# Hop one of a graph kernel without carried rows: the boundary sums added behind it, and the chain from sums to u two slots longer

## The chip, the cores and the metric

The kernel runs on one core of one Trainium2 chip. The metric is the device time of one execution in microseconds (us), the median of several. TensorE is called PE, VectorE DVE, ScalarE ACT, GpSimd POOL and SyncE SP, as in the profile; PEld is PE's weight load.

## The reference

`x` has 100,000 rows (nodes) of 256 float32. There are 25,000 edges `src -> dst` with a weight, sorted by `dst`. One hop takes `c'[n]` = the sum over the edges with `dst == n` of `weight * c[src]`. With `c0 = x` the reference makes three hops and multiplies the four tables by four 256 x 256 blocks of one shared weight:

```
c1 = spmm(x);  c2 = spmm(c1);  c3 = spmm(c2)
y  = concat(x, c1, c2, c3) @ W + bias
out = layernorm(x + y)            # over the 256 columns, eps 1e-5
```

Most nodes have no incoming edge, and their row needs `x @ W0` and the norm alone.

## The kernel before, in words

**Dense work.** The 100,000 rows are 195 units of 512 rows (128 partitions x 4 rows) and a tail. A unit is loaded by SP, turned on PE (four transposes of 128x128 for each half of a unit, a *pair*), copied to SBUF by ACT, multiplied by `W0` on PE (two passes for each 128x256 product, since the type is float32), taken out of PSUM by DVE with the bias (`copy_y`, into `y_ring`), measured (`bn_stats`), normalised by ACT and stored. A fixed number of units is dealt to every step of the sparse work, so that all engines run through one order written out by hand.

**Hop one (steps A).** The edges are cut into 197 tiles of 127 edges, and 3 empty ones fill them up to 200; 25 steps of 8 tiles (*slots* q = 0 to 7). In each step there are two dense units, four pairs. For a tile, POOL gathers the 127 source rows of `x` into rows 1 to 127 of `rows_in`; row 0 holds what was summed for the same destination in the tile before. DVE makes a 128x128 selection matrix from the keys (`select`), and PE multiplies selection and rows (`sum_first`): row r of the result is the sum of the edges of r's node. Row 0 of a result is what the next tile carries: ACT copies that row (1x256) from PSUM into row 0 of the next `rows_in` (`carry_into`, L1238), and the next `sum_first` waits for it.

**From sums to u.** Two tiles share a PSUM bank. ACT copies the sums of two tiles out (`copy_sums`, L1257), PE turns them (`turn_c1`, four transposes, L1542), ACT copies those (`copy_c1T`, L1264), PE multiplies them by `W1` into one bank, `ps_u[1]` (`multiply_u`, one call for each of the two tiles, L1554), and DVE takes that bank out (`copy_u`, L2046 and L2048). SP stores the sums to `c1_rows` and u to `u_rows`. There is only one such bank: the first `multiply_u` of a pair of tiles, `r == 0`, waits until `copy_u` of the pair before has ended (`until(pe, u_copied, 2 * j)`).

The order around this in a slot e = 8a + q is written out for each engine:

- PE: in an odd slot `multiply_u(e-4)` first; then the dense products of the slot; one small product that counts places (q = 1); `sum_first(e)`; in an even slot `multiply_u(e-4)` and `turn_c1`; two small products (`put_in_place`) from q = 4 on.
- DVE: selection of tile e + 2; in an odd slot `copy_u` and then `copy_y`; `match_tail`; two marks of places (q = 3 to 6); in an odd slot the measures of the pair, and with q = 1 and 5 also the end of a unit; then, in steps 0 to 4, parts of tables that later stages need.
- ACT: `carry_into`, `copy_sums` (even) or `copy_c1T` (odd), the dense copies and norms, and a sign count (`count_tiles`).
- POOL: sixteen indirect gathers a step: eight of `x` and eight of a table of keys.

**After hop one.** Ten list steps with one dense unit each: the last matches, a few products that number the edges whose source has a row of c1, and then, on POOL, 44 gathers of list entries. Hop two (steps B) gathers rows of `c1_rows` with POOL (`gather_b`), hop three (C) follows, and D adds the sparse rows of y to the dense ones and normalises them again.

Of the kernel before, what the change touches and what calls it, by code (L numbers as in the profile page):

```python
def gnn_program(nc, x, src, dst, edge_weight, weight, bias, out):
# [117 lines left out]
    c1_dram = nc.dram_tensor("c1_rows", (REAL * P, D), f32).ap()  # L119
# [12 lines left out]
    with ctx:  # L132
# [124 lines left out]
        scatter_idx = sb("scatter_idx", [P, G], i32)  # L257
        pointers = [sb(f"pointers{k}", [P, Q], i32) for k in range(2)]
# [66 lines left out]
        carry_mark = [tails_found[:, k, :] for k in range(Q)]  # L325
        vz_out = [t[:, :, :].rearrange("p (k h) d -> p k h d", h=2) for t in (u_out, sums)]
# [30 lines left out]
        x_loaded = sems("x_loaded", RING)  # L357
        xT_psum = sem("xT_psum")
# [55 lines left out]
        pointers_taken = own2_back  # L414

# [132 lines left out]
        def _(sp):  # L548
# [119 lines left out]
            for l in range(1, LIST_ALL):  # L668
                if l == 2:

                    for k in range(Q):
                        q = (AHEAD0 + k) % Q
                        sp.wait_ge(tailx_in[q], 16)
                        sp.dma_start(ahead_dram[k * P:(k + 1) * P, :], rows_in[q][:, :]).then_inc(rows_ready, 16)
                if l == LIST0 - 1:
                    sp.wait_ge(listed_copied, A_STEPS)
                    sp.dma_start(list_dram.rearrange("(p t) f -> p (t f)", p=P),
                                 listed[:, :, :].rearrange("p t f -> p (t f)")).then_inc(tables_stored, 16)
                if l < LIST_ALL - 1:
                    store_and_load(list_step(l))  # L680
# [175 lines left out]
        def _(pool):  # L856
# [117 lines left out]


# [15 lines left out]
            limit(REAL * P)  # L991
            for q in range(Q):
                gather_b(q, 0, A_STEPS + 1 if q == 0 else None, TILES, c1_dram)
            pool.wait_ge(pointers_stored, 16 * 15)
            limit(REAL * P)
            for b in range(B_STEPS):
                e = TILES + Q * b
                for q in range(Q):
                    if b + 1 < B_STEPS or q < G:
                        gather_b(q, (b + 1) % 3, A_STEPS + b + 2 if q == 0 else None, e + q + 1, c1_dram)  # L1000
                    point(q, b % 2, b % 3)
            pool.wait_ge(summed, TILES + Q * B_STEPS)
            limit(REAL * P)
            with pool.Fori(FIRST_GROUPS, n_groups) as g:
                e = TILES + G * g
                pool.wait_ge(gather_staged, A_STEPS + B_STEPS + 1 + G * (g - FIRST_GROUPS))
                limit(REAL * P)
                for q in range(G):
                    point(q, B_STEPS % 2, B_STEPS % 3)
                for q in range(G):  # L1010
                    gather_b(q, B_STEPS % 3, A_STEPS + B_STEPS + 1 + G * (g - FIRST_GROUPS) + q + 1, e + q + 1, c1_dram)
# [145 lines left out]
        def _(act):  # L1157
# [73 lines left out]
            def carry_into(e, row, last_row, gathers, first=False, tiles=1):  # L1231

                act.wait_ge(gathered[row], gathers)
                if first:
                    act.copy(rows_in[row][0:1, :], zeros[0:1, 0:D]).then_inc(carry_ready, 1)
                else:
                    act.wait_ge(summed, e)
                    act.copy(rows_in[row][0:1, :], last_row).then_inc(carry_ready, tiles)  # L1238
# [63 lines left out]

            for l in range(LIST_ALL):
                for q in range(Q):
                    dense_slot(list_step(l), q)

# [127 lines left out]
        def _(pe):  # L1434
# [92 lines left out]
            def sum_first(e, q):  # L1527
# [40 lines left out]

            def step_a(a, dense, place):
                if isinstance(a, int) and a == 3:  # L1570
                    pe.wait_ge(tables_ready, 1)
                for q in range(Q):
                    e = Q * a + q
                    if q % 2 == 1 and e >= G:
                        multiply_u(e - G)
                    dense_slot(dense, q)
                    if q == 1 and a >= 3:
                        count_places(a - 3)
                    if e < REAL:
                        sum_first(e, q)  # L1580
                    if q % 2 == 0 and e >= G:
                        multiply_u(e - G)
                    if q % 2 == 0 and e > 0:
                        turn_c1(e // 2 - 1)
                    if isinstance(a, int) and a == 0 and q == Q - 2:
                        pe.wait_ge(own_ready, 1)
                        turn_lists([[own_r[:, h, :] for h in range(2)]], lists_turned)
                    if isinstance(a, int) and a == 1 and q == Q - 2:
                        pe.wait_ge(own_ready, 2)
                        pe.matmul(ps_list[:, SLOTS:2 * SLOTS], ones[0:1, :], later[:, :], start=True, stop=True).then_inc(spread, 1)  # L1590
                    if q >= G and (not isinstance(a, int) or a >= 3):
                        for k in (2 * (q - G), 2 * (q - G) + 1):
                            put_in_place(a - 3, k, place)
# [4 lines left out]
            for l in range(LIST_ALL):  # L1598
                for q in range(Q):
                    dense_slot(list_step(l), q)  # L1600
                    if l == 0 and q == 0:
                        multiply_u(REAL - 1)
                    if l < LIST0 - 1:
                        if q == 1:
                            count_places(A_STEPS + l - 3)
                        if q >= G:
                            for k in (2 * (q - G), 2 * (q - G) + 1):
                                put_in_place(A_STEPS + l - 3, k, (A_STEPS + l - 3) % 3)
                    if l == LIST0 - 1 and q == 0:
                        pe.wait_ge(active_ready, A_STEPS)  # L1610
# [27 lines left out]
            pe.wait_ge(listed_ready, 1)  # L1638
            turn_lists([[t[:, h * P:(h + 1) * P] for h in range(2)] for t in (key_in2, own2_f)], listed_turned)
# [35 lines left out]
            def sum_tile(n, k):  # L1675
                pe.wait_ge(sel_ready, C_TILE + n + 1)
                pe.wait_ge(carry_ready, TILES + n + 1)
# [114 lines left out]
        def _(dve):  # L1792
# [6 lines left out]
            dve.memset(w_l[:, :, 1:P], 0.0)  # L1799
            dve.memset(w_l[:, :, 0:1], 1.0).then_inc(blank, 1)  # L1800
# [120 lines left out]
            def find_own(q):  # L1921
# [14 lines left out]
                if q == 5:  # L1936
                    dve.memset(later[:, :], float(ABSENT)).then_inc(own_ready, 1)

# [14 lines left out]
            def join_own():  # L1953
                dve.wait_ge(spread, 2)
                after(dve.tensor_tensor(own[:, :], own_T[:, :], ps_list[:, SLOTS:2 * SLOTS], ALU.min), own_chain, steps_done)

# [164 lines left out]
            def step_a(a, dense, place):  # L2121
                last = isinstance(a, int) and a == A_STEPS - 1

                for q in range(Q):
# [12 lines left out]
                    if q % 2 == 1 and e >= 5:  # L2137
                        copy_u((e - 5) // 2, (q - 5) % Q, 16 * (a if q >= 5 else a - 1))
# [12 lines left out]
                    if isinstance(a, int) and a == 2 and q < 3:  # L2151
                        if q == 0:
                            join_own()
                        fix_parts(q + 5)
                    if isinstance(a, int) and a == 3:
# [108 lines left out]
            for q in range(Q):  # L2264
                if q == 1:
                    copy_u(REAL // 2, Q - G, 16 * (A_STEPS - 1))
# [7 lines left out]
                dense_measure(dense, q)  # L2274
            rows_found(a - 2, (a - 2) % 3)
# [112 lines left out]
            def take_step(b):  # L2388

                for half in range(2):  # L2390
                    dve.wait_ge(pointers_in[2 * (b % 2) + half], 16 * G * (b // 2) + 16 * G)
# [25 lines left out]
            for b in range(B_STEPS):  # L2417
                for q in range(Q):
# [19 lines left out]
                    if b == 2 and q == 5:  # L2438
                        dve.wait_ge(spread, 3)
# [5 lines left out]
            with dve.Fori(FIRST_GROUPS, n_groups) as g:  # L2445
# [5 lines left out]
                dve.wait_ge(pointers_in[2 * (B_STEPS % 2)], 16 * G * (g - FIRST_GROUPS + B_STEPS // 2) + 16 * G)  # L2451
# [365 lines left out]
```

## Time and profile before

| | us |
|---|---|
| median of 3 runs | 1543.07 (1543.0 to 1545.3) |
| profiled execution, its own time | 1542.94 |
| its span | 1541.2 |
| PE busy | 1403.0 (91%) |
| DVE busy | 1236.3 (80%) |
| POOL busy | 1070.0 (69%) |
| ACT busy | 1042.7 (68%) |

The span runs from the first to the last instruction; what the profile times of an execution is therefore 1.7 us shorter than the execution's own time. Hop one lies from about 28 to 560 us, the list steps to about 664, hop two to about 803, hop three and D behind it.

### The profile page before, as it was taken

How to read it: one execution, taken by the hardware profiler on the slowest of the kernel's cores; microseconds unless marked ns; L12 is line 12 of the kernel's file. 1: busy time of each engine (PE TensorE's matmuls, PEld its weight loads, DVE VectorE, ACT ScalarE, POOL GpSimd, SP SyncE). 2: the span in 40 equal slices, each digit the busy share in tenths (PEclk: the TensorE clock that was granted, in tenths of full speed). 3: DMA queues.
4: the chain of work that ended last, by engine and by line, in shares of the span. 5: the costliest groups of instructions: out<-in, count | busy, mean ns of one | idle time of the engine just before them, and what ended most of it. 6: DMA issues, size and time to landing. Idle time of an engine off the chain costs nothing.

```text
span 1541.2 us, 30681 instructions
## 1 busy us (share of the span) xinstructions
PE 1403.0 (91%) x7904; PEld 1183.0 (77%) x7904; DVE 1236.3 (80%) x5056; ACT 1042.7 (68%) x2542; POOL 1070.0 (69%) x1046
## 2 busy tenths in 40 slices
PE   7999999999999997679998998888889888888994
PEld 5888888888888875468887877767767776677883
DVE  6877777777777777975547998868999999999774
ACT  4777777777777752343336777756777878787775
POOL 4577777777777754747755777773777777777774
PEclk9999999999999998899999999989999999999997
DMA  7888888888888875366749999989999999999863
GB/s 242 281 270 269 277 282 276 276 272 279 279 271 278 267 226 179 99 194 221 223 147 304 319 328 315 282 237 315 302 338 329 334 325 336 336 328 330 304 225 114
DMA packets 220182, 416.51 MB, mean 270 GB/s; under 512 B 31220, under 2 KB 143341, under 8 KB 220010
## 3 DMA queue, kind: packets, MB, share of 16 engines
q1 hardware_dynamic: 170390, 316.80, 60.7%
q0 software_dynamic: 48624, 97.04, 22.5%
q8 instruction: 66, 1.08, 0.3%
q10 hardware_dynamic: 996, 0.72, 0.2%
q14 instruction: 106, 0.87, 0.2%
HBM read 227.02 MB, written 199.86 MB: 277 GB/s over the span
## 4 chain that ended last, share of the span: by engine, by line
PE 51%; DVE 28%; issue 8%; DMA 6%; ACT 2%; DVEq 0%; POOL 0%; SPq 0%; POOLq 0%; ACTq 0%
PE ps_y L1458 18%; PE ps_u L1554 10%; DVE stats L1822 7%; DVE y_ring L1816 7%; PE ps_sum L1532 5%; PE ps_u L1505 5%; PE ps_xT L1447 4%; DVE sums L2682 3%; PE ps_u L1542 3%; DMA rows_in<-z_list_rows,gather_idx 2%; PE ps_sum L1496 1%; DVE cstats L2687 1%; DMA listed<-u_rows 1%; DVE mean_var L1831 1%; DVE rstd L1827 1%
## 5 line engine op out<-in xcount | busy, mean ns | idle before, releaser
L1458 PE MATMUL ps_y<-w_sb,xT 128*128 128x256 f32 x2704 | 703.0, 388 | 26.9 <-DVE y_ring L1816 14.1
L1458 PEld LDWEIGHTS ps_y<-w_sb,xT 128*128 128x128 f32 x2704 | 485.7, 193 | 93.1 <-ACT xT L1174 25.0
L1187 ACT ACTIVATE o_ring<-y_ring,shift,rstd 128x256 f32<-128x256 f32 (+1 forms) x782 | 422.0, 590 | 0.0
L1816 DVE TENSOR_TENSOR y_ring<-ps_y,bias 128x512 f32<-128x512 f32 x391 | 268.5, 687 | 82.9 <-PE ps_y L1458 70.3
L1822 DVE BATCH_NORM_STATS2 stats<-y_ring 128x6 f32<-128x256 f32 (+1 forms) x782 | 291.1, 414 | 4.5
L905 POOL DMA_INDIRECT rows_in<-in_x,gather_idx x200 | 201.3, 1006 | 85.5 <-issue 64.1
L905 POOL DMA_INDIRECT tails_found<-tail_keys,table_idx x200 | 200.6, 1003 | 81.0 <-issue 58.1
L909 POOL DMA_INDIRECT out_rows<-u_out,early_node x173 | 178.8, 1034 | 66.0 <-issue 42.7
L905 POOL DMA_INDIRECT rows_in<-out_rows,early_node x160 | 165.6, 1035 | 78.3 <-issue 45.0
L1447 PE MATMUL ps_xT<-ident,x_ring 128*128 128x128 f32 (+1 forms) x1244 | 193.1, 279 | 24.6 <-ACT xT L1174 18.3
L1174 ACT COPY xT<-ps_xT 128x512 f32<-128x512 f32 x284 | 162.4, 572 | 69.6 <-PE ps_xT L1447 68.3
L1554 PE MATMUL ps_u<-w_sb,cT 128*128 128x256 f32 x788 | 206.2, 384 | 0.0
L1447 PEld LDWEIGHTS ps_xT<-ident,x_ring 128*128 128x128 f32 (+1 forms) x1244 | 151.7, 143 | 56.9 <-ACT xT L1174 16.7
L1554 PEld LDWEIGHTS ps_u<-w_sb,cT 128*128 128x128 f32 x788 | 141.8, 190 | 15.8 <-issue 0.5
L1238 ACT COPY rows_in<-ps_sum 1x256 f32<-1x256 f32 x218 | 76.8, 352 | 82.4 <-PE ps_sum L1532 64.9
L2046 DVE COPY u_out<-ps_u 128x512 f32<-128x512 f32 x80 | 55.3, 691 | 92.3 <-PE ps_u L1554 51.7
L1178 ACT ACTIVATE std_all<-mean_var,eps 128x4 f32<-128x4 f32 x196 | 58.4, 298 | 97.8 <-DVE mean_var L1831 94.2
L1532 PE MATMUL ps_sum<-rows_in,sels 128*128 128x256 f32 x394 | 119.6, 385 | 3.2 <-ACT rows_in L1238 1.8
L1458 PE MATMUL ps_y<-w_sb,zeros 128*128 128x256 f32 x424 | 113.4, 387 | 6.5 <-ACT zeros L1174 5.1
L1381 ACT ACTIVATE u_out<-sums,cshift,crstd 128x256 f32<-128x256 f32 x173 | 101.6, 590 | 0.0
L1226 ACT ACTIVATE sign_out<-first_keys,source_key 128x197 bf16<-128x197 f32 x200 | 90.6, 453 | 0.0
L1035 POOL DMA_INDIRECT u_rows<-u_out,scatter_idx x44 | 70.5, 1601 | 29.0 <-issue 12.0
(355 smaller groups left out, 2224.0 us busy)
## 6 DMA issues: line engine op xcount, KB each, us to landing
x_ring<-in_x SPq DMA_DIRECT2D x195, 512.0 KB
out_rows<-o_ring SPq DMA_DIRECT2D x195, 512.0 KB, 4.0
c_rows<-sums SPq DMA_DIRECT2D x49, 512.0 KB
u_rows<-u_out SPq DMA_DIRECT2D x49, 512.0 KB
keys_bc<-u_rows SPq DMA_DIRECT2D x21, 512.0 KB, 6.8
listed<-u_rows SPq DMA_DIRECT2D x14, 512.0 KB, 9.6
u_out<-v_list_rows SPq DMA_DIRECT2D x44, 128.0 KB, 4.3
tails_found<-u_rows SPq DMA_DIRECT2D x11, 512.0 KB, 7.4
```

The lines of the kernel that those rows point to most:

```text
L905: pool.indirect_dma_start(dest, None, table, bass.IndirectOffsetOnAxis(ap=index, axis=0), bounds_check=bound, oob_is_err=False).then_inc(s ...
L909: pool.indirect_dma_start(table, bass.IndirectOffsetOnAxis(ap=index, axis=0), source, None, bounds_check=bound, oob_is_err=False).then_inc ...
L1174: act.copy(view[0], view[1]).then_inc(xT_copied, 1)
L1187: last = act.activation(o_ring[slot][0:rows, r * D:(r + 1) * D], y_ring[k][0:rows, r * D:(r + 1) * D], ACT.Identity, bias=shift[k][0:rows, ...
L1226: last = act.activation(sign_out[q][:, 0:KEYED], first_keys[:, :], ACT.Sign, scale=-1.0, bias=source_key[:, bass.ds(Q * a + q, 1)], accum_ ...
L1381: act.activation(co[q], cy[q], ACT.Identity, bias=cshift[half][:, k:k + 1], scale=crstd[half][:, k:k + 1]).then_inc(cnormed, 1)
L1447: last = pe.transpose(bank[:, q * P:q * P + rows], x_ring[slot][0:rows, at:at + P], ident[0:rows, 0:rows])
L1458: last = pe.matmul(ps_y[p % 2][0:rows, r * D:(r + 1) * D], columns_of(p)[0][:, q * P:q * P + rows], w_sb[:, c, :], start=c == 0, stop=c == ...
L1532: pe.matmul(ps_sum[e // 2 % 2][:, e % 2 * D:(e % 2 + 1) * D], sel[q % G][:, :], rows_in[q][:, :], start=True, stop=True).then_inc(summed, ...
L1554: last = pe.matmul(ps_u[1][:, r * D:(r + 1) * D], cT[j % 2][:, at:at + P], w_sb[:, KC + c, :], start=c == 0, stop=c == KC - 1)
L1816: dve.tensor_tensor(y_ring[k][0:rows, half * 2 * D:(half + 1) * 2 * D], ps_y[half][0:rows, :], bias2[0:rows, :], ALU.add).then_inc(y_copie ...
L1822: last = dve.bn_stats(stats[k][0:rows, r, :], y_ring[k][0:rows, r * D:(r + 1) * D])
```

## The change

Hop one's tiles no longer take a row over. Row 0 of `rows_in` gets weight 0, `carry_into` is gone from hop one, and `sum_first` waits for the gather itself. What a node's sum lacks, because its edges lie in two or more tiles, is added behind hop one: in step 2, DVE marks for every pair of tiles whether the earlier one's last key is the later one's first run (`find_same_keys`); in list step 2, SP loads the first row of each tile's sums back from `c1_rows`, PE multiplies it by those marks (`carries`), ACT copies the result, and POOL adds it to rows of `c1_rows` with two accumulating scatters; in list steps 4 to 6 the same carries are turned, multiplied by `W1`, copied and added to `u_rows` by two more scatters ahead of hop two's first gathers.

The chain from sums to u is moved two slots back: `multiply_u(e-6)` in place of `multiply_u(e-4)`, `turn_c1` in the odd slots behind `sum_first` in place of the even ones, `copy_sums` behind ACT's dense work, `copy_c1T` a pair of tiles later, and `copy_u` a pair later and at the very end of DVE's odd slot in place of ahead of `copy_y`.

```diff
@@ SP, list step 2
+                    for half in range(2):
+                        sp.wait_ge(halves_stored[half], 16 * A_STEPS)
+                    for half in range(2):
+                        sp.wait_ge(u_stored[half], 16 * A_STEPS)
+                    for h, n in enumerate((P, REAL - P)):
+                        sp.dma_start(first_carries[h][0:n, :],
+                                     c1_dram[h * P * P:(h * P + n) * P, :].rearrange("(t c) d -> t c d", c=P)[:, 0, :]).then_inc(first_carries_loaded, 16)
@@ POOL, ahead of the list gathers
+            def add_carries(table, rows, half):
+                for h in range(2):
+                    pool.reg_add(bound, nought, CROWS + SLOTS - 1)
+                    pool.indirect_dma_start(table, bass.IndirectOffsetOnAxis(ap=carried_to[:, h:h + 1], axis=0), rows[:, h, :], None,
+                                            bounds_check=bound, oob_is_err=True, compute_op=ALU.add).then_inc(carries_added[2 * half + h], 16)
+            pool.wait_ge(carries_copied, 4 + 1)
+            add_carries(c1_dram[:, :], carries, 0)
@@ POOL, ahead of hop two's first gathers
+            pool.wait_ge(carries_copied, 4 + 3)
+            add_carries(u_dram[0:CROWS + SLOTS, :], u_carries, 1)
+            for h in range(2):
+                pool.wait_ge(carries_added[h], 16)
@@ ACT, step_a
-                    if e < REAL:
-                        carry_into(e, q, ps_sum[(e - 1) // 2 % 2][0:1, (q + 1) % 2 * D:((q + 1) % 2 + 1) * D], 16 * a + 16, e == 0,
-                                   tiles_counted(e))
+                    if q % 2 == 1 and e >= 5:
+                        copy_c1T((e - 5) // 2)
+                    dense_slot(dense, q)
                     if q % 2 == 0 and e > 0:
                         copy_sums(e // 2 - 1, (q - 2) % Q, 16 * (a if q > 0 else a - 1))
-                    if q % 2 == 1 and e > 2:
-                        copy_c1T(e // 2 - 1)
-                    dense_slot(dense, q)
                     count_tiles(a, q)
@@ PE, sum_first
-                pe.wait_ge(carry_ready, e + 1)
+                pe.wait_ge(gathered[q], gathers)
@@ PE, step_a
-                    if q % 2 == 1 and e >= G:
-                        multiply_u(e - G)
+                    if q % 2 == 1 and e >= G + 2:
+                        multiply_u(e - G - 2)
                     dense_slot(dense, q)
...
-                    if q % 2 == 0 and e >= G:
-                        multiply_u(e - G)
-                    if q % 2 == 0 and e > 0:
-                        turn_c1(e // 2 - 1)
+                    if q % 2 == 0 and e >= G + 2:
+                        multiply_u(e - G - 2)
+                    if q % 2 == 1 and e >= 3:
+                        turn_c1((e - 3) // 2)
@@ PE, list steps 2, 4 and 5
+                    if l == 2 and q == 4:
+                        pe.wait_ge(first_carries_loaded, 16 + 32)
+                        pe.wait_ge(sum_copied, TILES)
+                        pe.matmul(ps_sum[0][:, 0:D], same_key[0][:, 0:P], first_carries[0], start=True, stop=True)
+                        pe.matmul(ps_sum[0][:, D:2 * D], same_key[0][:, P:SLOTS], first_carries[0], start=True, stop=False)
+                        pe.matmul(ps_sum[0][:, D:2 * D], same_key[1][0:REAL - P, P:SLOTS], first_carries[1][0:REAL - P, :],
+                                  start=False, stop=True).then_inc(carries_psum, 1)
+                    if l == LIST0 and q == 4:
...
+                                last = pe.transpose(ps_u[0][:, at:at + P], carries[:, h, c * P:(c + 1) * P], ident[:, :])
+                        last.then_inc(carries_psum, 1)
+                    if l == LIST0 + 1 and q == 4:
...
+                                last = pe.matmul(ps_u[1][:, h * D:(h + 1) * D], carriesT[:, at:at + P], w_sb[:, KC + c, :],
+                                                 start=c == 0, stop=c == KC - 1)
+                        last.then_inc(carries_psum, 1)
@@ DVE, step 2, q = 7
+            def find_same_keys():
+                dve.wait_ge(spread, 3)
+                for h in range(2):
+                    dve.memset(same_key[h][:, 0:1], 0.0)
+                    dve.scalar_tensor_tensor(out=same_key[h][:, 1:SLOTS], in0=ps_list[:, 1:SLOTS], scalar=dst_f[:, h, P - 1:P],
+                                             in1=upto_tile[:, h, 0:SLOTS - 1], op0=ALU.is_equal, op1=ALU.mult)
@@ DVE, step_a
-                    if q % 2 == 1 and e >= 5:
-                        copy_u((e - 5) // 2, (q - 5) % Q, 16 * (a if q >= 5 else a - 1))
                     dense_copy(dense, q)
...
+                    if q % 2 == 1 and e >= 7:
+                        copy_u((e - 7) // 2, (q - 7) % Q, 16 * (a if q >= 7 else a - 1))
@@ DVE, list step 0
-                if q == 1:
-                    copy_u(REAL // 2, Q - G, 16 * (A_STEPS - 1))
...
+                if q in (1, 3):
+                    copy_u((TILES + q - 7) // 2, (q - 7) % Q, 16 * (A_STEPS - 1))
```

The last `copy_u` and three `multiply_u` of hop one fall into list step 0, where there was one of each; SP's `store_u` waits for each copy as before, with the stores of sums and the loads of keys behind it in SP's order. The rest of the diff (spare rows of `c1_rows`, counts on shared semaphores, one memset for two) follows from this.

## Rows read from the trace of the kernel before

**Rows 1.** Windows of core 0: stretch, its length, busy us (instructions) by engine, PEclk, DMA, GB/s.
```profile
280.00:400.00 120.00, 120.00 (x685) 105.69 (x684) 87.31 (x390) 92.39 (x261) 90.09 (x90) 1.00 0.89 279
560.00:600.00 40.00, 32.49 (x163) 23.66 (x161) 28.94 (x166) 13.04 (x29) 17.60 (x19) 0.87 0.71 227
1200.00:1400.00 200.00, 177.58 (x1115) 142.96 (x1114) 197.87 (x749) 157.11 (x349) 151.28 (x147) 1.00 0.97 331
50.45:74.16 23.71, 23.56 (x125) 19.91 (x124) 22.62 (x63) 17.52 (x49) 15.01 (x15) 1.00 0.83 263
116.10:137.55 21.45, 21.45 (x124) 18.88 (x123) 17.21 (x75) 16.38 (x46) 16.58 (x17) 1.00 0.90 277
309.14:330.59 21.45, 21.45 (x124) 18.88 (x123) 15.70 (x71) 16.37 (x46) 15.12 (x16) 1.00 0.88 277
```
**Rows 2.** Timeline of PE in step 13: start, us, engine, line, out<-in, count.
```profile
311.33 1.03 PE L1554 MATMUL ps_u<-w_sb,cT 128*128 128x256 f32 x4
...
316.52 1.03 PE L1554 MATMUL ps_u<-w_sb,cT 128*128 128x256 f32 x4
317.39 0.60 PE L1542 MATMUL ps_u<-ident,sums 128*128 128x128 f32 x4
317.82 0.20 PE L1566 MATMUL ps_list<-record,to_places 128*128 128x9 bf16 x2
...
318.82 1.03 PE L1458 MATMUL ps_y<-w_sb,xT 128*128 128x256 f32 x4
```
**Rows 3.** Timeline of DVE in the same stretch; in brackets idle time and releaser.
```profile
303.86 0.69 DVE L1816 TENSOR_TENSOR y_ring<-ps_y,bias 128x512 f32<-128x512 f32 x1
...
305.40 0.17 DVE L2062 COPY record<-fixed_parts 128x56 bf16<-128x56 bf16 x1
...
309.14 0.69 DVE L1816 TENSOR_TENSOR y_ring<-ps_y,bias 128x512 f32<-128x512 f32 x1
...
311.20 0.34 DVE L2035 TENSOR_SCALAR sels<-keys_bc,segment_in,w 128x128 f32<-128x128 uint8 x1
...
314.56 0.69 DVE L1816 TENSOR_TENSOR y_ring<-ps_y,bias 128x512 f32<-128x512 f32 x1
...
316.42 0.33 DVE L2035 TENSOR_SCALAR sels<-keys_bc,segment_in,w 128x128 f32<-128x128 uint8 x1
...
319.08 0.69 DVE L2046 COPY u_out<-ps_u 128x512 f32<-128x512 f32 x1 [1.48 <-issue]
319.89 0.69 DVE L1816 TENSOR_TENSOR y_ring<-ps_y,bias 128x512 f32<-128x512 f32 x1
...
322.27 0.38 DVE L2035 TENSOR_SCALAR sels<-keys_bc,segment_in,w 128x128 f32<-128x128 uint8 x1
```
**Rows 4.** Timeline of PE and DVE in list step 3.
```profile
593.68 0.48 DVE L2307 TENSOR_SCALAR totals_bc<-ones,totals 128x128 f32<-128x128 f32 x2
...
594.22 1.13 PE L1626 MATMUL ps_u<-upto_tile,totals_bc 128*128 128x256 f32 x4 [0.30 <-DVE totals_bc L2307]
595.18 0.95 PE L1630 MATMUL ps_sum<-totals,upto_tile 128*128 128x1 f32 x8
```
**Rows 5.** Timeline of DVE in step 1.
```profile
55.65 0.69 DVE L1816 TENSOR_TENSOR y_ring<-ps_y,bias 128x512 f32<-128x512 f32 x1
...
59.76 0.44 DVE L2035 TENSOR_SCALAR sels<-keys_bc,segment_in,w 128x128 f32<-128x128 uint8 x1
```
**Rows 6.** Timeline of PE in step 0.
```profile
29.88 0.67 PE L1532 MATMUL ps_sum<-rows_in,sels 128*128 128x256 f32 x2 [0.62 <-ACT rows_in L1238]
...
33.98 0.67 PE L1532 MATMUL ps_sum<-rows_in,sels 128*128 128x256 f32 x2 [0.40 <-ACT rows_in L1238]
```
**Rows 7.** Timeline of POOL behind hop one.
```profile
599.88 1.04 POOL L905 DMA_INDIRECT entries<-listed_edges,list_idx  x1 [15.36 <-DVE list_idx L2183]
...
664.95 1.00 POOL L905 DMA_INDIRECT rows_in<-c_rows,gather_idx  x1 [7.04 <-issue]
```
**Rows 8.** Groups of the page: line, engine, op, count | busy us, mean ns | idle, releaser.
```profile
L1035 POOL DMA_INDIRECT u_rows<-u_out,scatter_idx x44 | 70.5, 1601 | 29.0 <-issue 12.0
```

More of the change, by code:

```diff
@@ L325, in gnn_program @@
         carry_mark = [tails_found[:, k, :] for k in range(Q)]
+        first_carries = [u_out[:, k, :] for k in range(2)]
+        carries = u_out[:, 4:6, :]
+        carriesT = cT[0]
+        u_carries = u_out[:, 6:8, :]
+        same_key = (own_T, late_f)
         vz_out = [t[:, :, :].rearrange("p (k h) d -> p k h d", h=2) for t in (u_out, sums)]
@@ L991, in _ @@
             limit(REAL * P)
+            for half in range(2):
+                pool.wait_ge(u_stored[half], 16 * A_STEPS)
+                limit(REAL * P)
+            pool.wait_ge(carries_copied, 4 + 3)
+            add_carries(u_dram[0:CROWS + SLOTS, :], u_carries, 1)
+            for h in range(2):
+                pool.wait_ge(carries_added[h], 16)
+                limit(REAL * P)
             for q in range(Q):
-                gather_b(q, 0, A_STEPS + 1 if q == 0 else None, TILES, c1_dram)
+                gather_b(q, 0, A_STEPS + 1 if q == 0 else None, TILES, c1_rows)
             pool.wait_ge(pointers_stored, 16 * 15)
             limit(REAL * P)
+            for h in range(2):
+                pool.wait_ge(carries_added[2 + h], 16)
+                limit(REAL * P)
             for b in range(B_STEPS):
@@ L1229, in count_tiles, with carry_into @@
                     last.then_inc(signs_ready, 1)
-            def carry_into(e, row, last_row, gathers, first=False, tiles=1):
+            def carry_into(e, row, last_row, gathers, first=False):
                 act.wait_ge(gathered[row], gathers)
@@ L1237, in carry_into @@
                     act.wait_ge(summed, e)
-                    act.copy(rows_in[row][0:1, :], last_row).then_inc(carry_ready, tiles)
+                    act.copy(rows_in[row][0:1, :], last_row).then_inc(carry_ready, 1)
             def copy_vz(e, k, turn):
@@ L1289, in step_a, with copy_carries @@
                     e = Q * a + q
-                    if e < REAL:
-                        carry_into(e, q, ps_sum[(e - 1) // 2 % 2][0:1, (q + 1) % 2 * D:((q + 1) % 2 + 1) * D], 16 * a + 16, e == 0,
-                                   tiles_counted(e))
+                    if q % 2 == 1 and e >= 5:
+                        copy_c1T((e - 5) // 2)
+                    dense_slot(dense, q)
                     if q % 2 == 0 and e > 0:
                         copy_sums(e // 2 - 1, (q - 2) % Q, 16 * (a if q > 0 else a - 1))
-                    if q % 2 == 1 and e > 2:
-                        copy_c1T(e // 2 - 1)
-                    dense_slot(dense, q)
                     count_tiles(a, q)
             each_a_step(step_a)
+            def copy_carries(n, dest, bank):
+                act.wait_ge(carries_psum, 2 + n)
+                act.copy(dest, bank[:, :]).then_inc(carries_copied, 1)
             for l in range(LIST_ALL):
                 for q in range(Q):
+                    if l == 0 and q == 1:
+                        copy_c1T(REAL // 2)
                     dense_slot(list_step(l), q)
+                    if l == 2 and q == 5:
+                        copy_carries(1, carries.rearrange("p k d -> p (k d)"), ps_sum[0])
+                    if l == LIST0 + 1 and q == 0:
+                        copy_carries(2, carriesT[:, :], ps_u[0])
+                    if l == LIST0 + 2 and q == 0:
+                        copy_carries(3, u_carries.rearrange("p k d -> p (k d)"), ps_u[1])
             dense_step(bridge_b)
@@ L1524, in _, with sum_first @@
                 dense_slot(first_step, q)
-            def sum_first(e, q):
+            def sum_first(e, q, gathers):
                 pe.wait_ge(sel_ready, e + 1)
-                pe.wait_ge(carry_ready, e + 1)
+                pe.wait_ge(gathered[q], gathers)
                 if e % 2 == 0:
@@ L1590, in step_a @@
                         pe.matmul(ps_list[:, SLOTS:2 * SLOTS], ones[0:1, :], later[:, :], start=True, stop=True).then_inc(spread, 1)
+                    if isinstance(a, int) and a == 2 and q == G:
+                        pe.wait_ge(tables_ready, 1)
+                        pe.matmul(ps_list[:, 0:SLOTS], ones[0:1, :], key_in[0:1, :], start=True, stop=True).then_inc(spread, 1)
                     if q >= G and (not isinstance(a, int) or a >= 3):
@@ L1599, in _ @@
                 for q in range(Q):
+                    if l == 0 and q == 1:
+                        multiply_u(TILES + q - G - 2)
                     dense_slot(list_step(l), q)
-                    if l == 0 and q == 0:
-                        multiply_u(REAL - 1)
+                    if l == 0 and q in (0, 2):
+                        multiply_u(TILES + q - G - 2)
                     if l < LIST0 - 1:
@@ L2154, in step_a @@
                         fix_parts(q + 5)
+                    if isinstance(a, int) and a == 2 and q == Q - 1:
+                        find_same_keys()
                     if isinstance(a, int) and a == 3:
```

45 lines of the change are left out of this document (35 added, 10 removed).

## The prediction

> **What bounds the kernel now.** The windows come first, since the edit lies almost wholly in hop one. There PE is busy 120.00 of 120.00 us at the full clock, with DVE at 87, ACT at 92 and POOL at 90 [rows 1]. PE being busy does not by itself mean that it works at its own pace, because ends of matmuls are modelled; so the timeline of PE is next. Its starts follow each other as the work does: a `multiply_u` takes 0.87 us to the next start (316.52 to 317.39), four transposes 0.43 us [rows 2], and no row of that stretch names a releaser. So PE's own work sets a step, 21.45 us for eight tiles and two dense units [rows 1], and the other engines wait for PE: DVE is busy 15.70 us of the 21.45 [rows 1], and its idle time stands ahead of `copy_u`, 1.48 us in one case [rows 3]. The handoff of the carried row ends last only in step 0, in two places, 0.62 and 0.40 us [rows 6]. Behind hop one, PE is busy 32.49 of 40 us [rows 1]; POOL idles 15.36 us ahead of the first list gather and 7.04 us ahead of hop two's first gather [rows 7].
>
> **The change part by part.**
>
> *No carry in hop one.* ACT loses 196 copies of one row. ACT does not bound this stage, so that is worth nothing there: PE covers it. What PE itself gets back is the two waits of step 0, 0.62 + 0.40 = 1.0 us [rows 6]; the waits of `sum_first` for the selection and the gather stay. Bounds 0 and 1.0; I take 1.0, as in step 0 nothing else is seen that would end at the same time.
>
> *The chain from sums to u.* The transposes and products are the same in number, so PE's work in a step is unchanged. What changes is a loop through one PSUM bank. `multiply_u` of a new pair waits for `copy_u` of the pair before, since there is only one `ps_u[1]`; PE runs its queue in order, so everything behind that product waits too: the dense products, the sums, and DVE's next `copy_y` with them. Before, DVE did `copy_u` as soon as the product had ended and only then `copy_y`, which left PE more than two us of slack. Now `copy_u` is the last thing in DVE's odd slot, behind `copy_y`, the match, two marks, the measures and the end of a unit.
>
> The loop, starting from `copy_y`. DVE's slot from the start of `copy_y` to where `copy_u` now stands is the distance from `y_ring` to the first instruction of the next slot [rows 3]: q = 1: 309.14 to 311.20, 2.06 us; q = 3: 314.56 to 316.42, 1.86; q = 5: 319.89 to 322.27, 2.38; q = 7: 303.86 to 305.40, 1.54. `copy_u` adds 0.69 [rows 3]. Then PE is let go: from the end of DVE's 593.68 + 0.48 to PE's start 594.22 is 0.06, and the first four passes behind a wait took 0.96 us in place of 0.87 [rows 4]; together I take 0.14. From the start of that first product to the next `copy_y` it is today 316.52 to 319.89, 3.37 us, or 311.33 to 314.56, 3.23 us, where no small products lie between [rows 2, 3]. `turn_c1` (317.39 to 317.82, 0.43 us [rows 2]) goes from inside that path to behind the next sum, so 2.94 and 2.80 us are left.
>
> So from one `copy_y` to the next the loop needs, against the distance of today (309.14, 314.56, 319.89 [rows 3], and 21.45 in all [rows 1]):
>
> - q 1 to 3: 2.06 + 0.69 + 0.14 + 2.80 = 5.69, today 5.42: 0.27 late
> - q 3 to 5: 1.86 + 0.69 + 0.14 + 2.94 = 5.63, today 5.33: 0.30 late
> - q 5 to 7: 2.38 + 0.69 + 0.14 + 2.94 = 6.15, today 5.42: 0.73 late
> - q 7 to 1: 1.54 + 0.69 + 0.14 + 2.80 = 5.17, today 5.28: in time
>
> PE stands 1.30 us longer in a step. Nothing takes that back: the order is in-line on both engines, and at the end of the loop DVE waits for `copy_y` again. For steps 5 to 24 this is 20 x 1.30 = 26.0 us. In step 24 two of the three empty tiles take 2 x 0.43 us of sums out of PE's time between the two ends of the loop, so that much more waiting shows: +0.9.
>
> Steps 0 to 4 have extra table work at the end of DVE's slots, and it now stands ahead of `copy_u`. In step 1 the slot of q = 3 is 55.65 to 59.76, 4.11 us in place of 1.86 [rows 5]. DVE is busy 22.62 us in that step against 15.70 [rows 1], 6.9 more; about three quarters of it lies in odd slots by the order in the code (an estimate), and PE's waiting grows by that: 1.3 + 5.2 = 6.5. Step 4 has 17.21 - 15.70 = 1.5 more [rows 1], three quarters of it 1.1; I take steps 2 to 4 like it, 3 x (1.3 + 1.1) = 7.2, which covers the marking of same keys in step 2 too. Step 0 has one such loop: 0.3.
>
> The end of hop one: two more products of 0.87 us and one more copy of 0.69 fall behind the last sum. The list chain runs through DVE's matches and POOL's look-ups, not through u, so it is not shifted by their whole length: bounds 0 and 1.7, I take 0.5, as PE and DVE are both not full there (32.49 and 28.94 of 40 us [rows 1]).
>
> Without the release and the stretch (0.14) the loops give 0.88 a step, so some 30 us in all in place of 41; with twice that 0.14 they give some 50. Both ends go into the range.
>
> *The carries.* SP's wait for the last stores and two small loads stand ahead of the `ahead` stores and the x loads of list step 2; x is loaded six units ahead, and the last u is copied one list step earlier. PE gets three products of 128x256, 3 x 0.43 = 1.3 us, in list step 2, where it waits for DVE anyway: bounds 0 and 1.3, I take 0.5. The transposes and products of list steps 4 and 5 (some 2.2 us of PE) and ACT's three copies lie beside POOL's 44 gathers back to back. The accumulating scatters: the nearest row is 1.60 us for one into `u_rows` [rows 8]; two of them, with 0.3 us of issue each, are 3.8 us. The first two fit into POOL's 15.36 us, the second two into its 7.04 us [rows 7]; behind them in POOL's queue stand the list gathers and hop two's gathers. Cost 0, or 7.6 us if neither cover holds.
>
> *SP in hop one.* `store_u` waits for each copy as before, now a pair later; the store of sums and the loads of keys stand behind it. The first keys of the next step are needed some two pairs of slots (10.8 us) after that copy, and no row shows DVE waiting for keys: 0.
>
> *The sum.* 26.0 + 0.9 + 6.5 + 7.2 + 0.3 + 0.5 + 0.5 - 1.0 = 40.9, on the profiled execution's own 1542.9 (median of the runs 1543.1, the same): 1583.8; I say 1583.
>
> One rule of the Trainium skill speaks for a worse end. PE is busy 177.58 of 200 us in a late stretch with the granted clock at 1.00, so idle time of a tenth, in short pieces, did not lower it; in hop one it would be about 6% [rows 1]. The Trainium skill's page "TensorE: Matmul & The Clock Gate" (section "A second HAM failure mode: psum-queue depth-cycling") tells of a kernel in which short idle times between groups of matmuls, from cycling through PSUM, made the clock go up and down; by it hop one could lose its full clock, and this case's late stretch does not bear that out.
>
> **The rivals.**
>
> *The copy is in time.* If `copy_u` ended within 2.48 us of `copy_y` (5.42 - 2.94), PE would never wait. For it: DVE idles 5.7 us in a step. Against: that idle time lies ahead of `copy_y`, which PE releases, and three of the four sums above are over 2.48 (2.75, 2.55, 3.07). Then only the small terms are left: 1542.9 - 1.0 + 1.0 = 1543, and with DVE free of its waits for u at the end of hop one perhaps 1539. This is the case on the other side.
>
> *Only the longest loop holds.* If DVE's slots are some 0.3 us shorter than the starts say, only q = 5 to 7 waits: 20 x 0.45 + 10 in the first steps: 1562.
>
> *The scatters are not hidden.* 7.6 us more: 1591.
>
> *The clock falls.* At the 0.87 of the list steps [rows 1] some 515 us of hop one would take 77 us more: 1660.
>
> **How the numbers follow.** Forecast 0.82 (own range 1572 to 1594, from the two ends of the release), scatters 0.05, longest loop alone 0.05, clock 0.02, in time 0.06, of which half is no change and half faster. A measurement of this kernel tells 0.2%, about 3 us, from no change. So faster 0.03, same 0.03, slower 0.94. The range 1567 to 1596 takes in the forecast's bounds and the scatters and leaves out the rest.
>
> **What would show it.** Right: in the timeline of hop one PE's `multiply_u` in even slots carries idle time released by DVE's `copy_u`, at q = 2, 4 and 6 and not at q = 0; DVE's `copy_u` no longer waits; a step takes 22.7 us; PE is busy about 94% there at clock 1.00; the wait of `sum_first` in step 0 for ACT is gone; POOL's gaps ahead of the first list gather and of hop two's first gather hold two scatters each. Wrong: a step of 21.4 us with PE's starts unbroken, waits of `turn_c1` or of sums for ACT or for gathers in place of those for DVE, or a list stage longer by more than 3 us.

## The result, and the profile after

The changed kernel takes 1590.69 us (median of 8 runs, 1586.11 to 1593.84) against 1543.04 us for the one before in the same session (8 runs, 1541.34 to 1546.72). The ratio is 1.0305 with a 95% interval of 1.029 to 1.0319: 47.7 us slower. The forecast was 1583, with a range of 1567 to 1596.

The groups of the profile's page show it first: `multiply_u` (L1605) waits for DVE's `copy_u` (L2142), and `copy_y` (L1898) waits for PE in return. (Line, engine, operation, count | busy, mean ns of one | idle before, releaser.)

```profile
L1898 DVE TENSOR_TENSOR y_ring<-ps_y,bias 128x512 f32<-128x512 f32 x391 | 268.5, 687 | 255.5 <-PE ps_y L1509 253.3
L1605 PE MATMUL ps_u<-w_sb,cT 128*128 128x256 f32 x788 | 201.2, 395 | 28.6 <-DVE u_out L2142 19.6
L1583 PE MATMUL ps_sum<-rows_in,sels 128*128 128x256 f32 x394 | 119.6, 385 | 1.0 <-DVE sels L2131 1.0
```

In the window of [rows 1] that had PE at 120.00 of 120.00, PE is now busy 115.22 at the same clock (the busy times stand in the order PE, PEld, DVE, ACT, POOL):

```profile
280.00:400.00 120.00, 115.22 (x638) 97.17 (x637) 79.89 (x363) 75.48 (x201) 83.54 (x84) 1.00 0.79 263
```

The timeline of DVE in a late step answers to [rows 3]. `copy_y` now idles for PE, and `copy_u` stands at the end of the slot with no wait in front of it:

```profile
312.32 0.69 DVE L1898 TENSOR_TENSOR y_ring<-ps_y,bias 128x512 f32<-128x512 f32 x1 [1.05 <-PE ps_y L1509]
...
314.38 0.68 DVE L2142 COPY u_out<-ps_u 128x512 f32<-128x512 f32 x1
...
318.08 0.69 DVE L1898 TENSOR_TENSOR y_ring<-ps_y,bias 128x512 f32<-128x512 f32 x1 [2.16 <-PE ps_y L1509]
...
319.94 0.67 DVE L2142 COPY u_out<-ps_u 128x512 f32<-128x512 f32 x1
...
323.77 0.69 DVE L1898 TENSOR_TENSOR y_ring<-ps_y,bias 128x512 f32<-128x512 f32 x1 [2.02 <-PE ps_y L1509]
...
326.15 0.68 DVE L2142 COPY u_out<-ps_u 128x512 f32<-128x512 f32 x1
...
329.99 0.69 DVE L1898 TENSOR_TENSOR y_ring<-ps_y,bias 128x512 f32<-128x512 f32 x1 [2.04 <-PE ps_y L1509]
```

The timeline of PE in the same step, against [rows 2]:

```profile
309.10 0.59 PE L1583 MATMUL ps_sum<-rows_in,sels 128*128 128x256 f32 x2
309.53 1.89 PE L1605 MATMUL ps_u<-w_sb,cT 128*128 128x256 f32 x8
311.25 1.03 PE L1509 MATMUL ps_y<-w_sb,xT 128*128 128x256 f32 x4
...
314.51 0.59 PE L1583 MATMUL ps_sum<-rows_in,sels 128*128 128x256 f32 x2
315.21 1.97 PE L1605 MATMUL ps_u<-w_sb,cT 128*128 128x256 f32 x8
317.01 1.03 PE L1509 MATMUL ps_y<-w_sb,xT 128*128 128x256 f32 x4
...
320.05 0.59 PE L1583 MATMUL ps_sum<-rows_in,sels 128*128 128x256 f32 x2
320.76 1.10 PE L1605 MATMUL ps_u<-w_sb,cT 128*128 128x256 f32 x4
...
325.82 0.59 PE L1583 MATMUL ps_sum<-rows_in,sels 128*128 128x256 f32 x2
326.98 1.10 PE L1605 MATMUL ps_u<-w_sb,cT 128*128 128x256 f32 x4 [0.56 <-DVE u_out L2142]
...
332.04 0.59 PE L1583 MATMUL ps_sum<-rows_in,sels 128*128 128x256 f32 x2
332.48 1.89 PE L1605 MATMUL ps_u<-w_sb,cT 128*128 128x256 f32 x8
```

Only one of these waits carries a releaser, since the modelled ends fill the short ones; the starts show all. Unhindered, a sum's start is 0.43 us before the next product's (309.10 to 309.53, and 0.44 at 332.04). By that the three products at 315.21, 320.76 and 326.98 start 0.27, 0.28 and 0.73 us late. Each starts 0.15 us after `copy_u` ends (314.38 + 0.68 = 315.06; 319.94 + 0.67 = 320.61; 326.15 + 0.68 = 326.83).

POOL's timeline behind hop one has both pairs of scatters in gaps, as [rows 7] offered them:

```profile
630.97 1.00 POOL L923 DMA_INDIRECT rows_in<-in_x,ahead_idx  x1 [0.30 <-issue]
638.39 1.61 POOL L983 DMA_INDIRECT c_rows<-u_out,carried_to  x1 [6.43 <-ACT u_out L1344]
640.30 1.57 POOL L983 DMA_INDIRECT c_rows<-u_out,carried_to  x1 [0.31 <-issue]
647.23 1.11 POOL L923 DMA_INDIRECT entries<-listed_edges,list_idx  x1 [5.36 <-DVE list_idx L2281]
...
705.57 1.60 POOL L983 DMA_INDIRECT u_rows<-u_out,carried_to  x1 [0.30 <-issue]
707.48 1.57 POOL L983 DMA_INDIRECT u_rows<-u_out,carried_to  x1 [0.31 <-issue]
712.06 1.08 POOL L923 DMA_INDIRECT rows_in<-c_rows,gather_idx  x1 [3.01 <-DVE gather_idx L1892]
```

To place the loss, take the `copy_y` of q = 1 as a step's mark. Of before they stand at 50.45, 74.16 and 137.55 [rows 1], and step 24's is the one row of before that was not shown yet:

```profile
545.08 0.69 DVE L1816 TENSOR_TENSOR y_ring<-ps_y,bias 128x512 f32<-128x512 f32 x1
```

Of after, the marks of steps 1, 2, 5 and 24:

```profile
47.25 0.69 DVE L1898 TENSOR_TENSOR y_ring<-ps_y,bias 128x512 f32<-128x512 f32 x1 [1.58 <-PE ps_y L1509]
...
79.95 0.68 DVE L1898 TENSOR_TENSOR y_ring<-ps_y,bias 128x512 f32<-128x512 f32 x1
...
151.37 0.69 DVE L1898 TENSOR_TENSOR y_ring<-ps_y,bias 128x512 f32<-128x512 f32 x1 [1.05 <-PE ps_y L1509]
...
587.73 0.69 DVE L1898 TENSOR_TENSOR y_ring<-ps_y,bias 128x512 f32<-128x512 f32 x1 [1.49 <-PE ps_y L1509]
```

| stretch | before | after | difference | predicted |
|---|---|---|---|---|
| start to step 1 | 50.45 | 47.25 | -3.2 | -0.7 |
| step 1 | 23.71 | 32.70 | +9.0 | +6.5 |
| steps 2 to 4 | 63.39 | 71.42 | +8.0 | +7.2 |
| steps 5 to 23 | 407.53 | 436.36 | +28.8 | +24.7 |
| step 24 to hop two's first gather | 119.87 | 124.33 | +4.5 | +3.2 |
| from there to the span's end | 876.25 | 876.84 | +0.6 | 0 |
| span | 1541.2 | 1588.9 | +47.7 | +40.9 |

### The profile page after: what moved, and what is told of

It reads as the page before. It is cut to its first block and busy times, and to the rows that moved or that the text cites. A ratio compares the mean times of both kernels' runs of the same rounds, so it can differ in the third digit from the quotient of the medians.

```text
span 1588.9 us, 30356 instructions
## 1 busy us (share of the span) xinstructions
PE 1426.1 (90%) x7924; PEld 1185.2 (75%) x7924; DVE 1229.3 (77%) x5062; ACT 992.0 (62%) x2348; POOL 1076.0 (68%) x1050
## 5 line engine op out<-in xcount | busy, mean ns | idle before, releaser
L1898 DVE TENSOR_TENSOR y_ring<-ps_y,bias 128x512 f32<-128x512 f32 x391 | 268.5, 687 | 255.5 <-PE ps_y L1509 253.3
L1605 PE MATMUL ps_u<-w_sb,cT 128*128 128x256 f32 x788 | 201.2, 395 | 28.6 <-DVE u_out L2142 19.6
L1605 PEld LDWEIGHTS ps_u<-w_sb,cT 128*128 128x128 f32 x788 | 140.6, 191 | 72.7 <-issue 55.9
L1267 ACT ACTIVATE sign_out<-first_keys,source_key 128x197 bf16<-128x197 f32 x200 | 93.2, 466 | 0.0
L1509 PEld LDWEIGHTS ps_y<-w_sb,zeros 128*128 128x128 f32 x424 | 72.5, 190 | 19.3 <-ACT zeros L1215 9.2
L1556 PE MATMUL ps_u<-w_sb,cT 128*128 128x256 f32 x352 | 82.9, 380 | 0.3 <-DVE cT L2507 0.3
```

The costliest lines, as they stand in the source:

```text
L1267: last = act.activation(sign_out[q][:, 0:KEYED], first_keys[:, :], ACT.Sign, scale=-1.0, bias=source_key[:, bass.ds(Q * a + q, 1)], accum_ ...
L1509: last = pe.matmul(ps_y[p % 2][0:rows, r * D:(r + 1) * D], columns_of(p)[0][:, q * P:q * P + rows], w_sb[:, c, :], start=c == 0, stop=c == ...
L1605: last = pe.matmul(ps_u[1][:, r * D:(r + 1) * D], cT[j % 2][:, at:at + P], w_sb[:, KC + c, :], start=c == 0, stop=c == KC - 1)
L1898: dve.tensor_tensor(y_ring[k][0:rows, half * 2 * D:(half + 1) * 2 * D], ps_y[half][0:rows, :], bias2[0:rows, :], ALU.add).then_inc(y_copie ...
```

## The experiments

The theory: `copy_u` at the end of DVE's slot makes PE's product, the next `copy_y` and with it the whole step late, and nothing else in the change matters. The rivals: the chain's lag of two slots, the moved ACT copies, or the added carries cost part of it.

**The copy put back ahead of `copy_y`**, all else as in the changed kernel:

```diff
@@ DVE, step_a
+                    if q % 2 == 1 and e >= 7:
+                        copy_u((e - 7) // 2, (q - 7) % Q, 16 * (a if q >= 7 else a - 1))
                     dense_copy(dense, q)
...
-                    if q % 2 == 1 and e >= 7:
-                        copy_u((e - 7) // 2, (q - 7) % Q, 16 * (a if q >= 7 else a - 1))
```

> The changed kernel with one thing put back: in the steps of hop one, copy_u of the same pair stands ahead of copy_y again and not at the end of DVE's odd slot; carries, scatters and the two-slot lag of products and transposes stay. Theory (one PSUM bank for u, and its copy behind DVE's whole slot, holds PE): PE no longer waits, a step is 21.45 us in place of 22.95, DVE idles for u again, and the time is 1542 to 1547 us. Rival A (the carries behind hop one, their products, loads and scatters, cost it): it stays at 1585 or more. Rival B (the lag itself, transposes in odd slots or sums copied late, costs it): it stays above 1575, with waits of PE for ACT.

Measured: 1544.52 us (1543.06 to 1548.68), ratio 1.0013 [1.0002, 1.0023]. The step is 21.45 us and PE is full again:

```profile
280.00:400.00 120.00, 120.00 (x680) 106.23 (x681) 87.83 (x389) 81.00 (x216) 89.92 (x90) 1.00 0.85 274
```

So 46 of the 47.7 us hang on the place of one copy. The same traces give a rough price for the lag and the carries: from the `copy_y` of q = 7 in step 23 to hop two's first gather it takes 127.06 us here, against 125.16 before and 125.66 with the carries' new way alone (below), so 1.4 us for emptying the longer chain (its drain) and 0.5 for the carries. These are single executions: the last kernel below, which has the lag too, takes 125.88.

**A memset of 128x256 ahead of each `copy_u`**, and the same memset behind it:

```diff
@@ DVE, step_a (ahead; in the other kernel the memset is the last line)
                     if q % 2 == 1 and e >= 7:
+                        dve.memset(idle_tile[:, :], 0.0)
                         copy_u((e - 7) // 2, (q - 7) % Q, 16 * (a if q >= 7 else a - 1))
```

> The changed kernel with a memset of 128x256 (0.27 us) put on DVE right ahead of each copy_u of hop one. Theory: the memset is inside the loop, so three loops of a step grow by 0.27 us each and the fourth, which has some 0.04 us to spare, by 0.23: 1.04 us a step in 20 steps and 1.1 in the first ones, some 25 us in all, 1612 to 1620 us. Rival (DVE's waits ahead of copy_y, some 2 us at a time, would absorb more work of DVE wherever it stands): no change, 1588 to 1593.

> The same memset of 0.27 us on DVE, right behind each copy_u of hop one. Theory: behind the copy DVE is outside the loop and idles 1 to 2 us before the next copy_y, so nothing changes: 1588 to 1594 us. Rival (DVE's amount of work is what counts, not its place): as much slower as with the memset ahead, some 25 us.

Measured: ahead 1613.24 us, ratio 1.0449 [1.0431, 1.0467], a step of 23.79; behind 1593.51 us, ratio 1.0321 [1.0304, 1.0338], a step of 22.95, as without it. The memset ahead, in DVE's timeline:

```profile
311.09 0.69 DVE L1899 TENSOR_TENSOR y_ring<-ps_y,bias 128x512 f32<-128x512 f32 x1 [2.05 <-PE ps_y L1510]
...
313.57 0.27 DVE L2257 MEMSET idle_tile<- 128x256 f32 x1
313.75 0.63 DVE L2143 COPY u_out<-ps_u 128x512 f32<-128x512 f32 x1
```

With the memset the copy starts 2.66 us behind `copy_y` (311.09 to 313.75), 0.28 later than the 2.38 without it (323.77 to 326.15 above), but it then takes 0.63 us in place of 0.68, so its end moves by 0.23. Three of the loops grow by 0.22 or 0.23 us and the fourth, which had a little to spare, by 0.17: 0.84 a step, not the 1.04 expected. What stands ahead of `copy_u` is paid in every loop; what stands behind it is free.

**The carries' new way alone**, with the chain from sums to u as before:

```diff
@@ PE, step_a (ACT's, DVE's and the first list step's places likewise as before)
-                    if q % 2 == 1 and e >= G + 2:
-                        multiply_u(e - G - 2)
+                    if q % 2 == 1 and e >= G:
+                        multiply_u(e - G)
...
-                    if q % 2 == 1 and e >= 3:
-                        turn_c1((e - 3) // 2)
+                    if q % 2 == 0 and e > 0:
+                        turn_c1(e // 2 - 1)
```

> The changed kernel with the whole chain from sums to u (copies, transposes, products, copy_u) put back to the slots of the kernel before; only the carries stay: none in hop one, their part added behind it. Theory: the two waits of PE in step 0 go (1.0 us), the products and scatters behind hop one cost 0 to 2 us, so 1541 to 1545 us. Rival A (the carries cost): 1560 or more. Rival C (hop one was paced by the handoff and only the chain hid that): 1535 or less.

Measured: 1543.25 us, ratio 1.0003 [0.9992, 1.0013], a step of 21.45: no change. Hop two's first gather comes 1.85 us earlier than before (663.10 against [rows 7]), but the span is only 1.3 us shorter, and the median does not show it.

**The kernel before with `copy_u` at the end of the slot**, so the late copy without the lag:

```diff
@@ DVE, step_a, kernel before
-                    if q % 2 == 1 and e >= 5:
-                        copy_u((e - 5) // 2, (q - 5) % Q, 16 * (a if q >= 5 else a - 1))
                     dense_copy(dense, q)
...
+                    if q % 2 == 1 and e >= 5:
+                        copy_u((e - 5) // 2, (q - 5) % Q, 16 * (a if q >= 5 else a - 1))
```

> The kernel before, carries and all, with one edit: copy_u of the same pair moved from ahead of copy_y to the end of DVE's odd slot. Theory: the place of copy_u alone makes the loop. Here turn_c1 (0.43 us) still lies inside it, and a release with its stretch costs 0.21 us as the changed kernel's trace shows, so the four loops need 6.19, 6.13, 6.65 and 5.67 us against 5.42, 5.33, 5.42 and 5.28: 3.2 us a step, 64 us in 20 steps, some 20 more in the first ones: 1615 to 1640 us, slower than the changed kernel. Rival (the slowdown needs the missing carry or the lag of two slots): 1540 to 1550.

Measured: 1634.29 us, ratio 1.0589 [1.0571, 1.0606], a step of 24.65. Two neighbouring marks in DVE's timeline, one of the four loops:

```profile
317.74 0.69 DVE L1816 TENSOR_TENSOR y_ring<-ps_y,bias 128x512 f32<-128x512 f32 x1 [2.60 <-PE ps_y L1458]
323.86 0.69 DVE L1816 TENSOR_TENSOR y_ring<-ps_y,bias 128x512 f32<-128x512 f32 x1 [2.45 <-PE ps_y L1458]
```

Here the four transposes of `turn_c1` lie inside PE's part of the loop; it takes 6.12 us, and 1.86 + 0.69 + 0.23 + 3.37 = 6.15 is the sum with the release and the stretch as measured in the changed kernel (0.15 + 0.08). So the two-slot lag is no cost in hop one: with the copy late it saves the 0.43 us of `turn_c1` in every loop.

**`copy_u` at three places further forward**: right behind `copy_y`; between the pair's measures and the end of a unit; and ahead of the table work of steps 0 to 4 alone.

```diff
@@ DVE, step_a (one place in each kernel)
                     dense_copy(dense, q)
+                    copy_u(...)   # right behind copy_y
...
                     dense_measure(dense, q)   # its unit_stats, and then its unit_end
+                    copy_u(...)   # between the two, or behind both and ahead of the tables
```

> The changed kernel with copy_u right behind copy_y, so that DVE waits once in a slot and not twice, and everything else of the change as it is. Theory: the loop needs 0.61 + 0.69 + 0.21 + 2.94 = 4.45 us, under 5.28, so PE never waits: a step of 21.45 us and 1542 to 1547 us. Rival (any copy behind copy_y makes PE wait): above 1560.

> The changed kernel with copy_u between the measures of a pair and the end of a unit (and ahead of the first steps' tables). Theory, loop by loop with 0.21 us for a release: q 1 to 3 needs 1.54 + 0.69 + 0.21 + 2.80 = 5.24 of 5.42, in time; q 3 to 5 stays 0.36 late; q 5 to 7 needs 1.86 + 0.69 + 0.21 + 2.94 = 5.70 of 5.42, 0.28 late; q 7 to 1 in time: 0.64 us a step, 22.1 us a step, 1556 to 1563 us in all. Rival (PE is held as soon as the copy stands behind the measures, by more than the sum of the loop): above 1570; or not at all: under 1550.

> The changed kernel with copy_u still behind all of the slot's regular work, but ahead of the table work that steps 0 to 4 do at the end of a slot. Theory: steps 5 to 24 stay at 22.95 us; what the tables add to the loops of steps 0 to 4 goes, 5.2 + 3 x 1.1 us and half of the 10 us at half clock in steps 1 and 2, so 8 to 13 us: 1578 to 1583 us, and the granted clock stays at full speed in steps 1 and 2. Rival (the first steps are slow for another reason): 1588 or more.

Measured, in the same order: 1550.0 us, ratio 1.0035 [1.0023, 1.0048], a step of 21.70; 1560.91 us, ratio 1.0117 [1.0098, 1.0136], a step of 22.07 (by the loops 22.09); 1582.29 us, ratio 1.0254 [1.0232, 1.0277], late steps of 22.95 and step 1 of 27.45 in place of 32.70.

The second is as the loops say. The third shows the tables' part, some 8 us, but its clock did not stay at the full level as expected: it was granted 0.50 from 65.4 to 72.2 us. The first missed its 21.45. In it, PE's `turn_c1` (L1593) starts 0.66 us behind its sum in q = 7, where 0.43 is usual, and ACT's copy of the turned sums (L1305) ends only at 306.55, behind a sign count (L1267). PE and ACT in that kernel:

```profile
306.04 0.60 PE L1583 MATMUL ps_sum<-rows_in,sels 128*128 128x256 f32 x2
306.70 0.63 PE L1593 MATMUL ps_u<-ident,sums 128*128 128x128 f32 x4
```

```profile
305.07 0.56 ACT L1298 COPY sums<-ps_sum 128x512 f32<-128x512 f32 x1
305.53 0.46 ACT L1267 ACTIVATE sign_out<-first_keys,source_key 128x197 bf16<-128x197 f32 x1
...
305.99 0.56 ACT L1305 COPY cT<-ps_u 128x512 f32<-128x512 f32 x1
```

**That copy moved ahead of the sign count**, with `copy_u` right behind `copy_y`:

```diff
@@ ACT, step_a
-                    if q % 2 == 1 and e >= 5:
-                        copy_c1T((e - 5) // 2)
                     dense_slot(dense, q)
                     if q % 2 == 0 and e > 0:
                         copy_sums(e // 2 - 1, (q - 2) % Q, 16 * (a if q > 0 else a - 1))
+                    if q % 2 == 0 and e >= 4:
+                        copy_c1T((e - 4) // 2)
                     count_tiles(a, q)
```

> copy_u right behind copy_y as in e6, and ACT's copy_c1T now follows copy_sums of the even slot, ahead of the sign count there, in place of standing at the head of the odd slot behind that count (0.46 us). In e6 it ended at 306.55 in step 13 and PE's turn_c1 behind it began 0.22 us later than its sum allowed. If that ACT link is what makes e6's step 21.70 in place of 21.45: it ends near 306.1, before the sum, a step is 21.45 us again (PE 120.00 of 120.00 in the late window), and the time is 6 us below e6, 1542 to 1547, ratio 1.000 to 1.003. Rival: the 0.25 us of e6 is DVE's, whose end of a unit stands behind copy_u and releases the norm later; then the copy of the turned sums moves and the step stays at 21.6 to 21.75, 1548 to 1553.

Measured: 1544.08 us (1540.8 to 1546.08), ratio 1.0001 [0.9991, 1.001]. PE is full, the step 21.45:

```profile
280.00:400.00 120.00, 120.00 (x684) 106.28 (x683) 85.62 (x389) 79.62 (x216) 89.92 (x90) 1.00 0.84 274
```

So the 0.25 us was ACT's link: the loop of `turn_c1` and `copy_c1T` through the other bank, `ps_u[0]`, is the next to bind once `copy_u` is early. No version tried is faster than the kernel before: in hop one PE's own work sets the step, and none of this shortens it.

## Why the prediction was right, and where its sizes were off

*The mechanism.* Right in each sign it named: waits at q = 2, 4 and 6 and none at q = 0, `copy_u` no longer waiting, the clock at 1.00 in the late steps, PE at 115.22 of 120 (96%; it said about 94%, and by the starts 1.50 of 22.95 us are lost, since modelled ends fill the short waits), `sum_first` no longer waiting for ACT, the scatters in POOL's gaps. The first and fifth kernels show it by themselves.

*The rate.* 1.50 a step in place of 1.30 (22.95 - 21.45). The loops measured 5.76, 5.69, 6.22 and 5.28 us; predicted were 5.69, 5.63, 6.15 and 5.28. DVE's distances came out to the hundredth (312.32 to 314.38 is 2.06, 323.77 to 326.15 is 2.38). The mis-sized term is the release with the stretch, 0.14: the release is 0.15 in place of 0.06 [rows 4], the stretch 0.08 in place of 0.09 (eight passes 1.80 from 315.21 to 317.01, 1.72 from 309.53 to 311.25). Together that is 0.23, 0.09 more than taken; the copy and the path behind it came out 0.02 or 0.03 shorter, so each of three loops is 0.06 or 0.07 longer than predicted, 0.20 a step: over 19 steps the 4 us between +24.7 and +28.8. The row it rested on was of another kind, a handoff of a small SBUF operand. The right row was in the trace of before, in the list steps, where a dense product waits for DVE's `copy_y` to empty its own PSUM bank:

```profile
600.61 0.68 DVE L1816 TENSOR_TENSOR y_ring<-ps_y,bias 128x512 f32<-128x512 f32 x1
```

```profile
601.44 1.97 PE L1458 MATMUL ps_y<-w_sb,xT 128*128 128x256 f32 x8 [1.73 <-DVE y_ring L1816]
```

From 600.61 + 0.68 = 601.29 to 601.44 is 0.15 us, and the eight passes take 1.97 as behind the waits of the changed kernel, against 1.89 unhindered.

*Steps 1 to 4.* +17.0 in place of 13.7. Putting the copy ahead of the tables took 8.4 us off the kernel's time (1590.69 to 1582.29; 7.8 by the profiled spans), against the 5.2 + 3 x 1.1 = 8.5 taken for them; but one of two falls of the clock went with it, so the tables alone cost less than that. The prediction had the clock at the full level throughout. Windows of after, step 1:

```profile
49.00:58.60 9.60, 6.24 (x32) 4.92 (x30) 7.53 (x22) 6.68 (x19) 7.47 (x7) 1.00 0.64 172
58.60:62.00 3.40, 3.21 (x8) 2.62 (x9) 2.15 (x7) 0.00 (x0) 2.00 (x2) 0.51 0.99 391
62.00:68.80 6.80, 4.99 (x27) 3.90 (x26) 5.36 (x16) 4.18 (x11) 3.48 (x4) 1.00 0.69 238
68.80:75.60 6.80, 6.80 (x20) 5.15 (x21) 2.15 (x5) 0.51 (x3) 1.01 (x2) 0.50 0.46 165
```

PE in the same step:

```profile
58.79 3.53 PE L1605 MATMUL ps_u<-w_sb,cT 128*128 128x256 f32 x8 [2.42 <-DVE u_out L2142]
...
67.59 1.10 PE L1605 MATMUL ps_u<-w_sb,cT 128*128 128x256 f32 x4 [1.81 <-DVE u_out L2142]
```

Twice PE stood waiting for `copy_u` (6.24 of 9.60 us busy, then 4.99 of 6.80), and twice the granted clock was then at its lower level, 1.2 GHz, for 10.2 us together. At the full level that work would take about half, by estimate some 5 us less, if nothing else bound it; the excess over the prediction in these steps is 3.3, of which the rate above gives 0.8. With the copy ahead of `copy_y`, right behind it or ahead of the unit's end there is no such stretch in these steps. That the falls come with the late copy is shown; what they cost was not separated by an experiment. The kernel with the copy ahead of the tables gives an estimate: its steps 1 to 4 take 9.1 us more than before, 6.0 of it by the rate, and the 3.1 left are close to half of its one fall of 6.8 us.

*The start.* -3.2 in place of -0.7. The carries' new way alone brings the mark of step 1 from 50.45 to 48.30, so 2.15 us, twice the two waits seen [rows 6]. The 1.05 more of the changed kernel can't be told from the spread of the others: in the seven other kernels with the carries' new way and the lag the mark lies between 47.53 and 49.53, and at 49.53 in the one that has only the memset behind the copy besides. Why more comes back than the two waits stays open.

*The end of hop one and the carries.* The carries cost 0.5 as predicted, step 24's two ends of the loop 2.6 in place of 2.2 (129.61 against 127.06 with the copy early), the drain 1.4 in place of 0.5, inside its bounds of 0 and 1.7. These three are +4.5 in place of 3.2. The split rests on single executions and is good to about 1 us: with the last kernel above the drain would be 0.2 and step 24 3.7.

*The rivals.* Copy in time and only the longest loop: refuted by the step. Scatters not hidden: its 1591 fits the measured time, but by chance; POOL's timeline has them in gaps, and the carries alone cost nothing. The clock at 0.87 through hop one: no. PE is busy 96% there, and 112.67 of 120 with the memset ahead of the copy, still at 1.00. Short waits of that sort did not lower it; it fell behind the long waits of step 1. The Trainium skill's page "TensorE: Matmul & The Clock Gate" (section "A second HAM failure mode: psum-queue depth-cycling") tells of short idle times between groups of matmuls that made the clock go up and down. The late steps have such idle times, 0.27 to 0.73 us in three loops of four, and do not bear it out. In step 1 the clock did go down and up, but behind waits of 2.42 and 1.81 us.

## What to carry to other kernels

Where an engine waits for a copy-out of the only PSUM bank, the place of that copy in the other engine's queue is a term of the step: add, around the loop, everything queued ahead of the copy, the copy, the release (here 0.15 us, and 0.08 more in the product behind it) and the waiting engine's work up to what the other engine waits for, and compare with today's distance. Take the release from a row of the same kind, wherever in the trace it stands: here it stood in the list steps, and the forecast used one of another kind. Idle time of the copying engine is no slack if it stands ahead of an instruction that the waiting engine releases. When such a link is loosened, work out the next loop too: here it was ACT's copy behind a sign count, 0.25 us a step.

## What the runs showed of the hardware

A product that waits for DVE's copy-out of its bank started 0.14 or 0.15 us after the copy's end where it stood waiting, before the change (601.44) as after it (315.21, 320.76, 326.98), and eight passes behind such a wait took 0.08 us longer than unhindered ones. A memset of 0.27 us ahead of a copy moved the copy's start by 0.28 us and its end by 0.23, and three loops of a step by as much. Short waits of PE in every step, 115.22 of 120 us busy, left the granted clock at 1.00; behind the long waits of step 1 (6.24 of 9.60 us busy, then 4.99 of 6.80) it was 0.51 and 0.50.
